# Gate sums of a gated linear attention layer: a prefix scan on VectorE instead of triangle matmuls on TensorE

### Which function is being tuned?

```python
gk = jax.nn.log_sigmoid(x @ gk_w1 @ gk_w2 + gk_b2) / GATE_NORM   # GATE_NORM = 16
...
Bcum = jnp.cumsum(gc, axis=3)          # along the 64 tokens of a chunk
causal = jnp.tril(jnp.ones((C, C), jnp.float32))
def step(Hst, inp):
    qi, ki, vi, bi = inp
    qg = qi * jnp.exp(bi) * scale
    kg = ki * jnp.exp(-bi)
    o_inter = jnp.einsum('bhcd,bhde->bhce', qg, Hst)
    A = jnp.einsum('bhtd,bhsd->bhts', qg, kg) * causal
    o_intra = jnp.einsum('bhts,bhse->bhte', A, vi)
    ...
```

### Which lines change?

The gate products are now formed with channels on partitions and tokens along the free axis, by exchanging the two operands of the matmul. VectorE writes `gk` into rows of 130 elements, 128 tokens with a zero at either side, and one `tensor_tensor_scan` over 520 elements (state = keep x state + gk, with `keep` zero where a half begins) makes the running sums in SBUF. To let both halves of a sequence count outward from the border between the chunks, the first 64 tokens of each sequence are stored in reverse order, by the order of the token ids. So the mask, the expert weights and the output order on the host follow. ScalarE reads the sums from SBUF rather than from PSUM, in two activations of four blocks each; which of exp(+sum) and exp(-sum) goes to q or k is swapped in the reversed half. The four triangle matmuls of each step are gone. VectorE runs the scan behind `gated` 0 and ahead of `sums` 1 in a middle step, and ahead of `gated` 0 in the last.

```diff
--- before.py
+++ after.py
...
 HALF13 = FC // 2 * C13
 RAW = W13 + FC * D
 BLK = 32
+SCAN = S + 2
 LK = 2 * BLK + RANK + 1
 TABLE_LN_EXP, TABLE_SILU = 6, 18
 
...
         v_sb = sb("v_sb", [P, 2, NV])
         sg = sb("sg", [P, 2, NV])
         lsig = sb("lsig", [P, 2 * D])
-        gk = sb("gk", [P, 2, D])
-        e_pos = sb("e_pos", [P, KT, PT])
-        e_neg = sb("e_neg", [P, KT, PT])
+
+        gk = sb("gk", [P, 2 * KT * SCAN])
+        run_sum = sb("run_sum", [P, 2 * KT * SCAN])
+
+        e_qk = sb("e_qk", [P, 2 * KT * 2, 2, CHUNK])
         qg = sb("qg", [P, KT, PT])
         kg = sb("kg", [P, KT, PT])
         am = sb("am", [P, 2, 2, 2, P])
...
         def _(pool):
 
 
-            def select(n, tile, op, fill, base, step, channel):
+            def select(n, tile, op, fill, base, step, channel, cols=P):
                 pool.wait_ge(consts, n)
                 nc.gpsimd.affine_select(out=tile, in_=tile, compare_op=op, fill=fill, base=base,
-                                        pattern=[[step, P]], channel_multiplier=channel).then_inc(consts, 1)
+                                        pattern=[[step, cols]], channel_multiplier=channel).then_inc(consts, 1)
 
             select(5, ident[:, :], ALU.not_equal, 1.0, 0, -1, 1)
 
-            select(6, mask[:, :], ALU.is_ge, 0.0, 0, 1, -1)
-
-            select(7, cum_w[0:CHUNK, :], ALU.is_ge, -1.0 / GATE_NORM, 0, 1, -1)
-
-            select(8, cum_w[CHUNK:P, :], ALU.is_ge, 0.0, -CHUNK, 1, -1)
+
+            select(6, mask[0:CHUNK, 0:CHUNK], ALU.is_ge, 0.0, 0, -1, 1, CHUNK)
+
+            select(7, mask[CHUNK:P, :], ALU.is_ge, 0.0, -CHUNK, 1, -1)
+
+            pool.wait_ge(consts, 8)
+            nc.gpsimd.memset(keep[:, :].rearrange("p (b h n) -> p (b h) n", h=2, n=CHUNK + 1)[:, :, 0:1], 0.0).then_inc(consts, 1)
             pool.wait_ge(consts, 9)
             pool.wait_ge(ids_done, 3)
 
...
                     o_high(bk, 0)
                 if on(fw):
                     j = fw
-                    act.wait_ge(cum_done, j + 1)
+                    act.wait_ge(scan_done, j + 1)
                     need(act, qg_done, j)
-                    nc.scalar.activation(e_pos[:, :, :].rearrange("p k n -> p (k n)"), cum_ps[:, :], ACT.Exp).then_inc(epos_done, 1)
                     need(act, kg_done, j)
-                    nc.scalar.activation(e_neg[:, :, :].rearrange("p k n -> p (k n)"), cum_ps[:, :], ACT.Exp, scale=-1.0).then_inc(eneg_done, 1)
+                    sums = run_sum[:, :].rearrange("p (b h n) -> p b h n", h=2, n=CHUNK + 1)[:, :, :, 0:CHUNK]
+                    factors = e_qk[:, :, :, :].rearrange("p (b h) w n -> p b (h w) n", h=2)
+                    nc.scalar.activation(factors[:, :, 1:3, :], sums, ACT.Exp, scale=1.0 / GATE_NORM).then_inc(epos_done, 1)
+                    nc.scalar.activation(factors[:, :, 0::3, :], sums, ACT.Exp, scale=-1.0 / GATE_NORM).then_inc(eneg_done, 1)
                 if late(fw):
                     v_copy(fw, 1)
                     o_high(bk, 0)
...
         def _(dve):
             nc.vector.memset(ident[:, :], 0.0).then_inc(consts, 1)
             nc.vector.memset(mask[:, :], float(DK) ** -0.5).then_inc(consts, 1)
-            nc.vector.memset(cum_w[0:CHUNK, :], 0.0).then_inc(consts, 1)
-            nc.vector.memset(cum_w[CHUNK:P, :], 1.0 / GATE_NORM).then_inc(consts, 1)
+            nc.vector.memset(keep[:, :], 1.0).then_inc(consts, 1)
+            nc.vector.memset(gk[:, :], 0.0).then_inc(consts, 1)
             nc.vector.memset(minus_half[:, :], -0.5).then_inc(consts, 1)
             nc.vector.memset(lr_x[:, :, :].bitcast(f32), 1.0).then_inc(ones_done, 1)
 
...
 
             def log_sigmoid(j):
                 dve.wait_ge(ln_done, j + 1)
-                need(dve, cum_done, j)
-                nc.vector.scalar_tensor_tensor(gk[:, :, :].rearrange("p a b -> p (a b)"), z_ps[:, :], 0.0,
-                                               lsig[:, :], ALU.min, ALU.subtract).then_inc(gk_done, 1)
+                need(dve, scan_done, j)
+                nc.vector.scalar_tensor_tensor(gk[:, :].rearrange("p (b n) -> p b n", n=SCAN)[:, :, 1:1 + S],
+                                               z_ps[:, :].rearrange("p (b n) -> p b n", n=S), 0.0,
+                                               lsig[:, :].rearrange("p (b n) -> p b n", n=S),
+                                               ALU.min, ALU.subtract).then_inc(gk_done, 1)
+
+            def running_sums(j):
+
+                need(dve, eneg_done, j)
+                dve.wait_ge(consts, 9)
+                wait_apart(dve, gk_done, j + 1, dve_passed)
+                nc.vector.tensor_tensor_scan(run_sum[:, :], keep[:, :], gk[:, :], 0.0, ALU.mult, ALU.add).then_inc(scan_done, 1)
 
             def second_residual(j):
                 dve.wait_ge(wo_done, j + 1)
...
                 norm(Hres, j, stats2, mv2, bn2_done, mv2_done, rstd2_done, xn2_done)
 
             def gated_qk(j):
+                def of_blocks(x):
+                    return x.rearrange("p (b n) -> p b n", n=CHUNK)
+
                 dve.wait_ge(epos_done, j + 1)
+                dve.wait_ge(eneg_done, j + 1)
                 dve.wait_ge(q_done, j + 1)
                 need(dve, a_done, j)
-                nc.vector.tensor_tensor(qg[:, :, :].rearrange("p k n -> p (k n)"), q_ps[:, :],
-                                        e_pos[:, :, :].rearrange("p k n -> p (k n)"), ALU.mult).then_inc(qg_done, 1)
-                dve.wait_ge(eneg_done, j + 1)
+                nc.vector.tensor_tensor(of_blocks(qg[:, :, :].rearrange("p k n -> p (k n)")), of_blocks(q_ps[:, :]),
+                                        e_qk[:, :, 0, :], ALU.mult).then_inc(qg_done, 1)
                 dve.wait_ge(k_done, j + 1)
-                nc.vector.tensor_tensor(kg[:, :, :].rearrange("p k n -> p (k n)"), k_ps[:, :],
-                                        e_neg[:, :, :].rearrange("p k n -> p (k n)"), ALU.mult).then_inc(kg_done, 1)
+                nc.vector.tensor_tensor(of_blocks(kg[:, :, :].rearrange("p k n -> p (k n)")), of_blocks(k_ps[:, :]),
+                                        e_qk[:, :, 1, :], ALU.mult).then_inc(kg_done, 1)
 
             def open_lr_low(t):
                 cols = slice(t * S, (t + 1) * S)
...
                     x2_low(cc)
                 if late(fw):
                     sums(bk, 1)
+                    running_sums(fw)
                     gated(bk, 0)
                     gated_qk(fw)
                     gated(bk, 1)
...
                     log_sigmoid(fw)
                     if on(bk):
                         gated(bk, 0)
+                    running_sums(fw)
+                    if on(bk):
                         sums(bk, 1)
                     j = en
                     dve.wait_ge(rstd_done, j + 1)
...
                 pe.wait_ge(lrx_dup_done, j + 2)
                 pe.wait_ge(lrx_lo_done, j + 2)
                 need(pe, am_done, 2 * j - 1)
-                for t in range(2):
-                    last = mm(z_ps[:, t * D:(t + 1) * D], lr_x[0:LK, 1, t * S:(t + 1) * S], lr_w[0:LK, 1, :],
+                for m in range(KT):
+                    last = mm(z_ps[:, m * PT:(m + 1) * PT], lr_w[0:LK, 1, m * P:(m + 1) * P], lr_x[0:LK, 1, :],
                               start=True, stop=True)
                 last.then_inc(z_done, 1)
 
...
                     values(bk, 1)
                 if on(fw) and on(bk):
                     v_proj(fw, 0)
-                if on(fw):
-                    j = fw
-                    pe.wait_ge(gk_done, j + 1)
-                    for t in range(2):
-                        for m in range(KT):
-                            last = mm(cum_ps[:, m * PT + t * S:m * PT + (t + 1) * S], gk[:, t, m * P:(m + 1) * P],
-                                      cum_w[:, :], start=True, stop=True)
-                    last.then_inc(cum_done, 1)
                 if late(fw):
                     v_proj(fw, 1)
                     o_transpose(bk, 0)
...
     def a(v):
         return np.asarray(v)
 
+    def inside_out(v):
+
+        return np.concatenate([v[:CHUNK][::-1], v[CHUNK:]], 0)
+
+    def of_rows(w):
+
+        return np.concatenate([w[:CHUNK // POS][::-1], w[CHUNK // POS:]], 0)
+
     def chunks(w):
 
-        w = a(w).reshape(E, KT, P, F)
+        w = of_rows(a(w)).reshape(E, KT, P, F)
         full = w[:, :, :, :(FC - 1) * P].reshape(E, KT, P, FC - 1, P).transpose(0, 2, 3, 1, 4)
         return full, w[:, :, :, (FC - 1) * P:].transpose(0, 2, 1, 3)
 
     (f1, t1), (f3, t3) = chunks(L0_ffn_w1), chunks(L0_ffn_w3)
     w13 = np.concatenate([np.stack([f1, f3], 4).reshape(E, P, -1), np.stack([t1, t3], 3).reshape(E, P, -1)], 2)
 
-    w2 = a(L0_ffn_w2)
+    w2 = of_rows(a(L0_ffn_w2))
     w2 = np.concatenate([w2] + [w2[:, (FC - 1) * P:]] * (P // FT - 1), 1).reshape(E, FC, P, D).transpose(0, 2, 1, 3).reshape(E, P, -1)
 
     low_rank = np.zeros((3, BLK, 2, D), a(L0_tok_lora_B).dtype)
...
     low_rank[0::2, RANK, 1] = a(L0_attn_gk_b2)
```

(12 more changed lines are left out.)

### Where does the old version spend its time?

One profiled execution on the slowest core, in us unless ns is written; L12 is line 12 of the kernel. 1 busy time (PEld: TensorE's weight loads), 2 busy tenths in 40 slices (PEclk: granted clock), 3 DMA queues, 4 the chain that ended last, 5 costly groups with the idle time before them and its releaser, 6 DMA issues.

```text
span 293.2 us, 6016 instructions
## 1 busy us (share of the span) xinstructions
PE 262.8 (90%) x1920; PEld 236.6 (81%) x1920; DVE 234.9 (80%) x500; ACT 164.0 (56%) x305; POOL 115.7 (39%) x148
## 2 busy tenths in 40 slices
PE   0399899999999999999999859989898989898995
PEld 0187888989889898898997739979797979797994
DVE  3457677788877978788768875999999999999974
ACT  4147574985767758767595423545554636464520
POOL 5804042343351533615022333754545455454400
PEclk9999999999999999999999986999999999999999
DMA  4682712102021020110010128327373829252000
GB/s 124 197 321 72 273 55 40 37 11 66 1 38 36 2 74 0 38 36 0 0 38 0 36 82 331 109 93 235 143 248 129 280 97 293 83 179 73 1 36 36
DMA packets 11218, 28.89 MB, mean 99 GB/s; under 512 B 1376, under 2 KB 5984, under 8 KB 11200
## 3 DMA queue, kind: packets, MB, share of 16 engines
q1 hardware_dynamic: 10432, 26.44, 25.9%
q0 software_dynamic: 768, 2.23, 3.8%
HBM read 24.47 MB, written 4.19 MB: 98 GB/s over the span
## 4 chain that ended last, share of the span: by engine, by line
PE 67%; DVE 13%; issue 10%; ACT 4%; POOL 3%; DMA 1%; DVEq 0%; ACTq 0%; POOLq 0%
PE bank L1014 16%; PE bank L1015 15%; PE bank L1016 15%; DVE e_lo L960 4%; PE bank L1060 4%; PE bank L1276 3%; PE bank L1277 3%; PE bank L1107 3%; PE bank L1087 2%; DVE o_hi L986 2%; PE bank L1279 2%; PE bank L1207 2%; DVE og L983 2%; DVE v_sb L969 2%; PE bank L1138 1%
## 5 line engine op out<-in xcount | busy, mean ns | idle before, releaser
L491 POOL TENSOR_TENSOR e_lo<-raw,e_hi 128x512 fp32r<-128x512 f32 (+1 forms) x42 | 51.9, 1242 | 50.3 <-ACT e_hi L502 50.2
L1014 PE MATMUL bank<-x_hi,e_hi 128*128 (+1 forms) x176 | 51.6, 293 | 1.7 <-DVE x_lo L952 1.7
L502 ACT ACTIVATE e_hi<-raw 128x512 fp32r<-128x512 f32 (+2 forms) x96 | 45.3, 500 | 9.9 <-PE bank L1279 8.3
L1015 PE MATMUL bank<-x_lo,e_hi 128*128 (+1 forms) x176 | 50.6, 287 | 0.0
L1016 PE MATMUL bank<-x_hi,e_lo 128*128 (+1 forms) x176 | 50.5, 287 | 0.0
L664 ACT ACTIVATE am<-bank 128x256 f32<-128x256 f32 (+1 forms) x48 | 18.4, 384 | 48.2 <-PE bank L1016 48.2
L1014 PEld LDWEIGHTS bank<-x_hi,e_hi 128*128 128x128 f32 x176 | 34.6, 197 | 3.0 <-DVE x_lo L952 2.1
L1276 PE MATMUL bank<-e_hi,o_hi 128*128 128x256 f32 x96 | 28.9, 301 | 7.5 <-DVE v_sb L969 7.2
L1015 PEld LDWEIGHTS bank<-x_lo,e_hi 128*128 128x128 f32 x176 | 34.7, 197 | 0.0
L1016 PEld LDWEIGHTS bank<-x_hi,e_lo 128*128 128x128 f32 x176 | 34.6, 196 | 0.0
L986 DVE CAST o_hi<-og 128x256 fp32r<-128x256 f32 (+1 forms) x48 | 28.9, 602 | 1.6
(11 more groups left out here) (118 smaller groups left out, 670.7 us busy)
## 6 DMA issues: line engine op xcount, KB each, us to landing
raw<-w SPq DMA_DIRECT2D x16, 768.0 KB, 5.3
raw<-w SPq DMA_DIRECT2D x8, 640.0 KB, 5.1
scratch<-Hres SPq DMA_DIRECT2D x8, 256.0 KB, 2.2
sg<-scratch SPq DMA_DIRECT2D x8, 256.0 KB, 5.2
out<-v_sb SPq DMA_DIRECT2D x8, 256.0 KB, 4.9
raw<-w_attn SPq DMA_DIRECT2D x1, 1024.0 KB, 5.5
raw<-w_attn SPq DMA_DIRECT2D x1, 528.0 KB, 3.7
raw<-w_o SPq DMA_DIRECT2D x1, 512.0 KB, 4.0
```

The costliest lines, as they stand in the source:

```text
L491: nc.gpsimd.tensor_tensor(e_lo[:, a:a + n], raw[1 - s][:, a:a + n], e_hi[:, a:a + n].bitcast(f32), ALU.subtract).then_inc(w13_lo_done, 1)
L502: return nc.scalar.activation(dst, src, ACT.Copy)
L1014: mm(out, wh, xh, start=k == 0, stop=False)
L1015: mm(out, wh, xl, start=False, stop=False)
```

### How fast was the old version?

| | before |
|---|---|
| time, median of 3 | 295.93 us (295.82 to 296.21) |
| span of the profiled execution | 293.2 us |
| TensorE matmul busy | 262.8 us, 90% |
| VectorE busy | 234.9 us, 80% |
| ScalarE busy | 164.0 us, 56% |
| GpSimd busy | 115.7 us, 39% |
| TensorE in the chain that ended last | 67% of the span |
| middle steps, 65 to 141 us | TensorE busy all 19.00 us of every 19.00, VectorE 15.57 to 15.81 |
| granted TensorE clock in the steps | 1.00 (that is 2.4 GHz) |

### Did it help?

Run time went up by 2.5%.

The change made the kernel slower. The kernel before took 295.88 us (median of 4, 295.80 to 296.21) and the kernel after 303.58 us (median of 4, 302.63 to 304.50). The ratio is 1.0247, with a 95% interval of 1.0222 to 1.0272.

The account below looks back on a forecast made before the run. The prediction took TensorE to wait for VectorE's og halves, the second delayed by the scan. Its terms summed as 295.9 + 6.0 + 1.1 + 0.2 = 303.2 us; it predicted 303.0 us, range 299.5 to 304.8.

Parts of the forecast that it names:

- The step that the removed matmuls save nothing in the middle steps: Middle steps: without the triangle matmuls, 1.04 us each step, TensorE waits 1.0 us for VectorE's product, so nothing is saved.
- The term of the scan's length: VectorE, each step: the scan over 520 elements costs 1.1 us, between one pass of 0.6 and two of 1.2.
- The step that the second half of `og` shifts by the scan's whole length: Middle steps: needing GpSimd's scales, the second og half shifts 1.1 us, to 102.7; TensorE gets a new 1.0 us wait.
- Steps 1 to 6 together: Steps 1 to 6 each grow by TensorE's new wait of 1.0 us for the second og half: 6.0 us.
- The last step: Last step: the scan stands ahead of the q and k products, for which TensorE already waits: 1.1 us more.
- The step that step 0 gains nothing: Step 0: no gain, as its exponentials start when they did.
- The longer memsets: Start of the kernel: the longer memsets may add 0.2 us.
- The rival outcome: Both og halves come early as the log-sigmoid chain moves up; eight times 1.04 us kept, 287.6 us; faster given 0.05.

### Why the prediction came out right, and what in it was off

The forecast was 303.0 us, in a range of 299.5 to 304.8 us, slower; the kernel took 303.58 us where the kernel before took 295.88 us. The main cause is the scan's own time on VectorE. In a middle step it moves the second half of `og` back by 1.14 us, TensorE now waits 0.94 us there, and six steps pay that. A scan added to the unchanged kernel, with its matmuls kept and nothing reading the scan, gave a ratio to the kernel before of 1.0281 (1.0228 to 1.0334), where the whole change gave 1.0247 (1.0222 to 1.0272), and the same step of 19.9 us against 18.92 us.

- The step that the removed matmuls save nothing in the middle steps: shown. They took 1.04 us a step, and TensorE was busy all of the step. But the transposes behind them need a product of VectorE (`og`, first half) that ended 0.06 us before they began. With the matmuls left out and nothing in their place the kernel stayed where it was (ratio 0.9992, 0.9962 to 1.0021), the step was 18.91 us and a wait of 0.93 us for `og` had appeared. A full engine is not the same as an engine that sets the time: some of its work may fill a gap that would be there anyway.
- The term of the scan's length: forecast at 1.1 us, from between one pass of 0.6 us and two of 1.2 us; measured 1.15 us of VectorE's row and 1.23 us as an instruction, for 520 elements a partition. A one-pass product over the same elements moves VectorE on by 0.60 us, so the scan runs at about half its rate (1.15 / 0.60 = 1.9). With that product in the scan's place the step fell from 19.9 to 19.37 us, and the ratio to the kernel before was 1.0154 (1.0089 to 1.0220). The Trainium skill (DVE: opcode table, instruction layouts, handler registers and perf-mode slots, Datapath and trigger behaviour) states half throughput for this scan; the trace agrees.
- The step that the second half of `og` shifts by the scan's whole length since it waits for GpSimd's scales: it starts 4.39 us after the first half where it was 3.25 us, 1.14 us more, and VectorE idles 0.30 us in front of it for the scales. TensorE had about 0.1 us to spare, so a step grows by 0.98 us; the forecast was 1.0. Moving the head sums ahead of the scan took that idle time away and made the step 0.33 us shorter in the trace, but the measured time (ratio 1.0261, 1.0198 to 1.0324) shows no gain.
- Steps 1 to 6 together: forecast 6.0 us. From the `gk` of step 1 to that of step 7 it took 111.76 us before (38.86 to 150.62) and 117.49 us after (39.27 to 156.76): 5.73 us.
- The last step: forecast 1.1 us; it grew by 1.47 us (from the last `gk` to the last mask 7.36 us before, 8.83 us after). The missing part is that the q product now waits for both exponentials: the first ended at 161.82 us and the second at 162.33 us, and VectorE, done with `og` at 162.17 us, began the q product at 162.42 us. The forecast had the scan in this place and overlooked that wait.
- The step that step 0 gains nothing since its exponentials start when they did: they began at 25.92 us, against 26.05 us before, and the scores at 29.61 us, against 29.68 us. TensorE came earlier, and its wait there for a copy of ScalarE grew from 0.41 to 1.73 us. But step 0 also loses, which the forecast put at nothing: from its `gk` to that of step 1 it took 15.46 us in place of 14.75 us. While the scan ran, GpSimd's copy of the token ids took 1.05 us and not 0.18 us, so the second gather behind it started 4.27 us after the first `gk` and not 3.40 us. TensorE's transposes of the gathered rows began 3.64 to 3.95 us after that start in all six kernels; their wait, which the trace puts down to "issue", grew from 0.49 to 0.97 us. That the gathers end this wait is read from the code and these distances, and no run tests it. Another input, VectorE's `x_lo` for the matmuls right behind, was also late: it ended 0.06 us before the transposes began.
- The longer memsets: forecast 0.2 us. The first gather went out at 4.48 us and not 4.00 us, but the first `gk` came at 23.81 us against 24.11 us before. With the triangle matmuls left out, and so with the same start as before, it came at 24.84 us. Single traces scatter by more than this term, so whether it was right is not shown.

The sum of the forecast without rounding was 7.3 us of growth. Up to the last mask the traces have 0.71 us in step 0, 5.73 us in steps 1 to 6, 1.47 us at the end, less 0.30 us at the opening: 7.61 us. Against the forecast these are errors of +0.71, -0.27, +0.37 and -0.50 us, which partly cancelled, so that the total came so close is in part luck; the bulk, steps 1 to 6, came out by the mechanism that was forecast. The rival outcome, that the log-sigmoid chain would move up and the 8.3 us be kept, is ruled out by the run without the matmuls, in which it did not move up.

### What carries over to other kernels?

Before work is taken off a full engine, look at the instruction behind it: when did its other input become ready? If only just, the removed time becomes a wait there. Where work moves to another engine, price it by what stands behind it in that engine's fixed order, and follow the chain through third engines: 1.15 us of scan delayed sums, then GpSimd's scales, then the next product. An operation whose result is used late should stand behind the one whose result another engine is waiting for, though here this order took back only a third of the loss of a step in the trace (0.33 of 0.98 us) and nothing that the measured time shows. A scan placed still later, behind the second `og`, was not run.

### What did the runs show of the hardware?

Not expected was how strongly VectorE and GpSimd block each other when both read SBUF. With the scan (two SBUF inputs) running, GpSimd's operation on four elements a partition took 0.94 to 0.95 us in all six middle steps of the kernel with the sums first, and ended with the scan; with no such operation beside it, it takes 0.19 us. In the last step of the kernel after, where it also meets the scan, it took 0.95 us, and beside the one-pass product 0.47 us. The copy of the token ids in step 0 behaves the same way: 1.05 us beside the scan, 0.57 us beside the one-pass product, 0.18 us alone.

The other way round, VectorE's subtraction `e_lo` on 128x256 elements, both inputs in SBUF, takes 0.42 us among the experts. In the steps it meets a subtraction of GpSimd: it took 0.69 us before, where it began 0.90 us behind GpSimd's, and 1.72 us after, where the shifted order laid it over the whole of GpSimd's. In both it ended 0.29 to 0.30 us behind GpSimd's, whose own time stayed at 1.29 us. The timelines of VectorE and then of GpSimd, in the kernel before and then in the kernel after:

```profile
85.74 0.69 DVE L907 TENSOR_TENSOR e_lo<-raw,e_hi  x1
84.84 1.29 POOL L415 TENSOR_TENSOR e_lo<-raw,e_hi  x1
...
185.72 0.42 DVE L960 TENSOR_TENSOR e_lo<-raw,e_hi 128x256 fp32r<-128x256 f32 x1
```

```profile
88.03 1.72 DVE L929 TENSOR_TENSOR e_lo<-raw,e_hi  x1
```

```profile
88.17 1.29 POOL L420 TENSOR_TENSOR e_lo<-raw,e_hi  x1
```

In this kernel the 1 us more fell into VectorE's free time, since TensorE waited for nothing behind it. The Trainium skill (SBUF — State Buffer, Who interferes with whom) says that a `tensor_tensor` with both inputs in SBUF contends with GpSimd's reads; the trace agrees, and the scan behaves the same way here. Reading the sums from SBUF rather than from PSUM changed little for ScalarE: its exponentials took 0.63 and 0.62 us where they took 0.59 and 0.60 us.
